# Splitting keys and queries into bf16 parts at other times, in a four-layer transformer kernel

**Trace summary.** How to read it: one execution, slowest core, us unless ns; L and a number is a source line. 1 busy time by engine, 2 the same in 40 slices (tenths; PEclk the granted TensorE clock), 3 DMA queues, 4 the chain that set the end, 5 groups by cost and what they waited for, 6 DMA issues and landing times. The chain is left out here.

```text
span 1370.9 us, 45252 instructions
## 1 busy us (share of the span) xinstructions
PE 1057.7 (77%) x17759; PEld 805.2 (59%) x17759; DVE 883.1 (64%) x2194; ACT 662.9 (48%) x1633; POOL 545.5 (40%) x997
## 2 busy tenths in 40 slices
PE   5698897999769997799807999984689974776640
PEld 4377786566447776489803777763368764444430
DVE  5677776555849886643364566757679857973325
ACT  4366575222448785166602455552558774442210
POOL 2566420100457620442164455210577410367860
PEclk9799999999969998899956899997789985885555
DMA  7654401910346503033215443201556421503338
GB/s 227 191 174 150 151 5 35 311 37 1 108 161 219 196 4 140 27 95 87 73 42 193 147 133 127 77 3 62 170 182 200 134 60 49 215 13 53 51 38 306
DMA packets 116638, 159.28 MB, mean 116 GB/s; under 512 B 15632, under 2 KB 93520, under 8 KB 115664
## 3 DMA queue, kind: packets, MB, share of 16 engines
q1 hardware_dynamic: 108240, 146.97, 32.4%
q0 software_dynamic: 8192, 9.45, 3.5%
HBM read 106.76 MB, written 49.59 MB: 114 GB/s over the span
## 5 line engine op out<-in xcount | busy, mean ns | idle before, releaser
L619 DVE TENSOR_REDUCE a_m<-psum 128x4 f32<-128x512 f32 x512 | 328.7, 683 | 138.2 <-PE psum L517 65.5
L661 ACT ACTIVATE a_pt<-psum 128x512 f32<-128x512 f32 x512 | 294.2, 601 | 164.7 <-PE psum L550 160.9
L509 PE MATMUL psum<-t_q,t_k 32*128 32x128 bf16 x4096 | 173.6, 221 | 6.7 <-ACT a_pt L661 3.4
L509 PEld LDWEIGHTS psum<-t_q,t_k 32*128 32x128 bf16 x4096 | 124.5, 95 | 55.4 <-issue 33.6
L559 PE MATMUL psum<-a_pt,v_x 128*32 128x128 f32 x4096 | 146.5, 282 | 6.3 <-issue 5.3
L502 PE MATMUL psum<-t_k,t_q 32*128 32x128 bf16 x2048 | 117.1, 226 | 34.6 <-PEq L311 20.6
L559 PEld LDWEIGHTS psum<-a_pt,v_x 128*32 128x32 f32 x4096 | 108.5, 112 | 23.1 <-issue 9.6
L706 POOL CAST max_parts<-a_m 128x16 bf16<-128x16 f32 x128 | 25.2, 197 | 233.5 <-DVE a_m L619 233.4
L550 PE MATMUL psum<-a_mt,minus_sb 32*128 32x128 bf16 x2048 | 107.7, 220 | 2.4 <-issue 2.1
L502 PEld LDWEIGHTS psum<-t_k,t_q 32*128 32x128 bf16 x2048 | 75.0, 93 | 38.9 <-issue 25.5
L550 PEld LDWEIGHTS psum<-a_mt,minus_sb 32*128 32x128 bf16 x2048 | 78.8, 96 | 17.1 <-issue 4.3
(11 more groups left out here) (282 smaller groups left out, 2580.4 us busy)
## 6 DMA issues: line engine op xcount, KB each, us to landing
t_k<-thirds SPq DMA_DIRECT2D x128, 256.0 KB, 3.8
t_q<-thirds SPq DMA_DIRECT2D x128, 256.0 KB, 4.1
thirds<-gates SPq DMA_DIRECT2D x64, 384.0 KB, 3.2
sum_rows<-zero_row SPq DMA_DIRECT2D x1, 8448.0 KB, 30.7
end_sums<-sum_rows SPq DMA_DIRECT2D x16, 512.0 KB, 10.4
w_up<-in_f_up SPq DMA_DIRECT2D x1, 4096.0 KB, 16.6
slots_x<-zero_row SPq DMA_DIRECT2D x2, 1536.0 KB, 9.9
e_xb<-slots_x SPq DMA_DIRECT2D x48, 64.0 KB
```

What stands on the lines that cost most here:

```text
L509: nc.tensor.matmul(turned_bank[job % 3][:, j * P:(j + 1) * P], keys[r, g % 3, half, j, within(t)], queries[r, g % 3, half, j, within(t)], ...
L619: nc.vector.reduce_max(m[:, t % 2, 4 * r:4 * r + 4], score_bank[job % 3].rearrange("p (h k) -> p h k", h=4), AX).then_inc(maxed, 1)
L661: nc.scalar.activation(pt[:, t % 2, 4 * r:4 * r + 4, :].rearrange("p h q -> p (h q)"), turned_bank[job % 3], ACT.Exp, scale=scale).then_in ...
```

**Old kernel.**

| what | before |
|---|---|
| median of 3 runs | 1376.55 us |
| profiled execution, its own time | 1372.67 us |
| its span | 1370.9 us |
| busy PE / DVE / ACT / POOL | 1057.7 / 883.1 / 662.9 / 545.5 us |
| mean granted TensorE clock | 0.856 |
| POOL, one job of parts: L263, L265, L271, L273 | 0.61, 1.15, 0.61, 1.16 us |
| POOL waiting for DVE's maxima (L706 <- L619) | 233.4 us |
| DMA, issue to landing: store of parts / load of keys / of queries | 3.2 / 3.8 / 4.1 us |

**Computes.**

```python
q = query @ Wq.T + bq            # 16 heads of 8
k = key @ Wk.T + bk
v = value @ Wv.T + bv
scores = jnp.einsum('bhqd,bhkd->bhqk', q, k) / jnp.sqrt(jnp.float32(hd))
attn = jax.nn.softmax(scores, axis=-1)
out = jnp.einsum('bhqk,bhkd->bhqd', attn, v)
...
x = x + _L1_xattn_ref(_layernorm(x, axis=-1), ctx_1024, ctx_1024, ...)
x = x + _L1_ffn_ref(_layernorm(x, axis=-1), ...)
```

**Patch.** The number of first key groups whose parts are made one block earlier is 3, 6, 4 and 6 for layers 0 to 3: in the setup, in the last block of layer 0's feed-forward part, in the block `places` of layer 1's, and in layer 2's. Those blocks also store the parts and wait for the last two stores. The projection makes the next keys (3, 2, 3 and 2 groups) and queries 0, 1 and 2; it loads only keys 0 and 1 and queries 0. Queries 1 are loaded at the start of the attention, where 7, 5, 6 and 5 jobs are left, at fixed steps, two operations in a step.

```diff
+def third_pieces(space):
+    pieces = space[:, 0:3 * GN].bitcast(BF16).rearrange("p (b s n) -> p b s n", b=2, s=3)
+    return pieces, space[:, 3 * GN:4 * GN]
 class Thirds:
-    RING, OPS = 3, 4
+    OPS = 4
-    EARLY = 4
+    RING, PACE, FIRST_KEYS = 3, 2, (3, 6, 4, 6)
+    NEXT_KEYS = (range(3, 6), range(6, 8), range(4, 7), range(6, 8))
+    LATER = (((QUERY, 3, 0), (QUERY, 4, 2), (QUERY, 5, 6), (KEY, 6, 10), (QUERY, 6, 13), (KEY, 7, 16), (QUERY, 7, 19)),
+             ((QUERY, 3, 0), (QUERY, 4, 4), (QUERY, 5, 8), (QUERY, 6, 12), (QUERY, 7, 16)),
...
     def __init__(self, nc, c, layer, own):
-        self.jobs = [(self.KEY, 0), (self.KEY, 1), (self.QUERY, 0), (self.QUERY, 1)]
-        self.jobs += [(side, g) for g in range(2, NG) for side in (self.KEY, self.QUERY)]
+        self.jobs = [(self.KEY, g) for g in self.NEXT_KEYS[layer]] + [(self.QUERY, g) for g in range(self.RING)]
+        self.early = len(self.jobs)
+        self.jobs += [(side, g) for side, g, _ in self.LATER[layer]]
...
+class FirstKeys:
+    def __init__(self, nc, c, layer, space):
+        self.jobs = [(Thirds.KEY, g) for g in range(Thirds.FIRST_KEYS[layer])]
...
+def third_step(nc, c, s, pool, n, k):
     side, g = s.jobs[n]
+    if k == 0:
+        if n >= 2:
+            pool.wait_ge(s.stored[n % 2], 16 * (n // 2))
+        nc.gpsimd.tensor_copy(s.pieces[:, n % 2, 0, :], whole).then_inc(s.made, 1)
...
+def first_keys_sync(nc, c, s, sp):
+    for n in range(len(s.jobs)):
+        thirds_store(nc, c, s, sp, n)
+    for n in (len(s.jobs) - 2, len(s.jobs) - 1):
+        thirds_stored(s, sp, n)
 # project, sync
-            thirds_store(nc, c, thirds, sp, 0)
-            thirds_store(nc, c, thirds, sp, 1)
-            thirds_load(nc, c, thirds, sp, 0)
-            thirds_load(nc, c, thirds, sp, 1)
-            for n in range(2, thirds.EARLY):
+            thirds_load(nc, c, thirds, sp, thirds.KEY, 0)
+            for n in range(thirds.early - 3):
                 thirds_store(nc, c, thirds, sp, n)
-                thirds_load(nc, c, thirds, sp, n)
+                if n == 0:
+                    thirds_load(nc, c, thirds, sp, thirds.KEY, 1)
+            thirds_store(nc, c, thirds, sp, thirds.early - 3)
+            thirds_load(nc, c, thirds, sp, thirds.QUERY, 0)
+            thirds_store(nc, c, thirds, sp, thirds.early - 2)
 # project, gpsimd
-            for n in range(thirds.EARLY):
-                if n >= 2:
-                    pool.wait_ge(q_ready, n - 1)
-                thirds_first(nc, c, thirds, pool, n)
-                thirds_rest(nc, c, thirds, pool, n)
+            for n in range(thirds.early):
+                side, g = thirds.jobs[n]
+                if side == thirds.QUERY:
+                    pool.wait_ge(q_ready, g + 1)
+                elif layer < 2 and g >= EARLY:
+                    pool.wait_ge(keys.k_kept, g - EARLY + 1)
+                for k in range(thirds.OPS):
+                    third_step(nc, c, thirds, pool, n, k)
 # attend, sync
+            thirds_load(nc, c, thirds, sp, thirds.QUERY, 1)
+            thirds_store(nc, c, thirds, sp, thirds.early - 1)
+            thirds_load(nc, c, thirds, sp, thirds.KEY, 2)
+            thirds_load(nc, c, thirds, sp, thirds.QUERY, 2)
...
 # attend, gpsimd
-            thirds_first(nc, c, thirds, pool, thirds.EARLY)
-            thirds_rest(nc, c, thirds, pool, thirds.EARLY)
             for i in range(NT + 2):
                 parts(i - 1)
                 spread_values(i - 2)
-                n = thirds.EARLY + 1 + i // 2
-                if n < len(thirds.jobs):
-                    (thirds_rest if i % 2 else thirds_first)(nc, c, thirds, pool, n)
+                for n, (_, _, start) in enumerate(thirds.LATER[layer], thirds.early):
+                    for k in range(thirds.OPS):
+                        if i == start + k // thirds.PACE:
+                            third_step(nc, c, thirds, pool, n, k)
 # places and layer 2's feed-forward part, gpsimd (in layer 0's: one job after each of groups 1 to 6;
 # in the setup: each job after its k_kept)
+            for n in range(len(split.jobs)):
+                for k in range(Thirds.OPS):
+                    third_step(nc, c, split, pool, n, k)
 # all four blocks, sync, after the block's own DMAs
+            first_keys_sync(nc, c, split, sp)
```

More of the change, by code:

```diff
@@ L232, in context_vector @@
     nc.vector.tensor_tensor(c.keys[s.layer][:, g * GN:(g + 1) * GN], s.rot[:, 0], s.rot[:, 1], ALU.add).then_inc(s.k_ready, 1)
+def third_pieces(space):
+    pieces = space[:, 0:3 * GN].bitcast(BF16).rearrange("p (b s n) -> p b s n", b=2, s=3)
+    return pieces, space[:, 3 * GN:4 * GN]
 class Thirds:
     QUERY, KEY = 0, 1
-    RING, OPS = 3, 4
+    OPS = 4
     SLOTS = (((0, 0), (0, 1), (1, 2), (1, 2)), ((0, 2), (1, 2), (0, 0), (1, 1)))
-    EARLY = 4
-    def __init__(self, nc, c, layer, own):
-        self.layer = layer
-        self.jobs = [(self.KEY, 0), (self.KEY, 1), (self.QUERY, 0), (self.QUERY, 1)]
-        self.jobs += [(side, g) for g in range(2, NG) for side in (self.KEY, self.QUERY)]
+    RING, PACE, FIRST_KEYS = 3, 2, (3, 6, 4, 6)
+    NEXT_KEYS = (range(3, 6), range(6, 8), range(4, 7), range(6, 8))
+    LATER = (((QUERY, 3, 0), (QUERY, 4, 2), (QUERY, 5, 6), (KEY, 6, 10), (QUERY, 6, 13), (KEY, 7, 16), (QUERY, 7, 19)),
+             ((QUERY, 3, 0), (QUERY, 4, 4), (QUERY, 5, 8), (QUERY, 6, 12), (QUERY, 7, 16)),
+             ((QUERY, 3, 0), (QUERY, 4, 4), (QUERY, 5, 8), (QUERY, 6, 12), (KEY, 7, 16), (QUERY, 7, 20)),
+             ((QUERY, 3, 0), (QUERY, 4, 4), (QUERY, 5, 8), (QUERY, 6, 12), (QUERY, 7, 16)))
+    def __init__(self, nc, c, layer, own):
+        self.layer, self.first_keys = layer, self.FIRST_KEYS[layer]
+        self.jobs = [(self.KEY, g) for g in self.NEXT_KEYS[layer]] + [(self.QUERY, g) for g in range(self.RING)]
+        self.early = len(self.jobs)
+        self.jobs += [(side, g) for side, g, _ in self.LATER[layer]]
+        self.sources = (c.qT, c.keys[layer])
         self.made, *self.stored = semaphores(nc, c, f"t{layer}", "made st0 st1")
@@ L251, in __init__ @@
             q=([P, self.RING, 2, 4, GN], BF16), k=([P, self.RING, 2, 4, GN], BF16))))
[L252 to L257, removed]
-    side, g = s.jobs[n]
-    whole = (c.qT, c.keys[s.layer])[side][:, g * GN:(g + 1) * GN]
-    if n >= 2:
[L262 to L265, removed]
@@ L268, in thirds_rest, with number @@
[L268 to L274, removed]
+        self.pieces, self.rest = third_pieces(c.gates.rearrange("p t e -> p (t e)"))
+    def number(self, side, g):
+        return self.jobs.index((side, g))
@@ new lines @@
+class FirstKeys:
+    def __init__(self, nc, c, layer, space):
+        self.jobs = [(Thirds.KEY, g) for g in range(Thirds.FIRST_KEYS[layer])]
+        self.sources = (None, c.keys[layer])
+        self.made, *self.stored = semaphores(nc, c, f"f{layer}", "made st0 st1")
+        self.pieces, self.rest = third_pieces(space)
+def third_step(nc, c, s, pool, n, k):
+    side, g = s.jobs[n]
+    whole = s.sources[side][:, g * GN:(g + 1) * GN]
+    if k == 0:
+        if n >= 2:
+            pool.wait_ge(s.stored[n % 2], 16 * (n // 2))
+        nc.gpsimd.tensor_copy(s.pieces[:, n % 2, 0, :], whole).then_inc(s.made, 1)
+    else:
+        pool.wait_ge(s.made, 4 * n + k)
+    if k == 1:
+        nc.gpsimd.tensor_tensor(s.rest, whole, s.pieces[:, n % 2, 0, :], ALU.subtract).then_inc(s.made, 1)
+    if k == 2:
+        nc.gpsimd.tensor_copy(s.pieces[:, n % 2, 1, :], s.rest).then_inc(s.made, 1)
+    if k == 3:
+        nc.gpsimd.tensor_tensor(s.pieces[:, n % 2, 2, :], s.rest, s.pieces[:, n % 2, 1, :],
+                                ALU.subtract).then_inc(s.made, 1)
@@ L277, in thirds_store, with thirds_stored, thirds_load @@
 def thirds_store(nc, c, s, sp, n):
     side, g = s.jobs[n]
-    sp.wait_ge(s.made, s.OPS * (n + 1))
+    sp.wait_ge(s.made, 4 * (n + 1))
     sp.dma_start(c.thirds[side][g].rearrange("s m j n -> (m j) s n"), s.pieces[:, n % 2]).then_inc(s.stored[n % 2], 16)
-def thirds_load(nc, c, s, sp, n, turned_jobs=None):
-    side, g = s.jobs[n]
+def thirds_stored(s, sp, n):
     sp.wait_ge(s.stored[n % 2], 16 * (n // 2 + 1))
-    if g >= s.RING:
-        sp.wait_ge(turned_jobs, 4 * GT * (g - s.RING + 1))
+def thirds_load(nc, c, s, sp, side, g):
+    if side == s.QUERY or g >= s.first_keys:
+        thirds_stored(s, sp, s.number(side, g))
@@ L324, in _ @@
         def _(sp):
-            thirds_store(nc, c, thirds, sp, 0)
-            thirds_store(nc, c, thirds, sp, 1)
-            thirds_load(nc, c, thirds, sp, 0)
-            thirds_load(nc, c, thirds, sp, 1)
-            for n in range(2, thirds.EARLY):
-                thirds_store(nc, c, thirds, sp, n)
-                thirds_load(nc, c, thirds, sp, n)
+            thirds_load(nc, c, thirds, sp, thirds.KEY, 0)
+            for n in range(thirds.early - 3):
+                thirds_store(nc, c, thirds, sp, n)
+                if n == 0:
[3 more added lines that the diff above has]
```

(36 more changed lines are left out.)

**After the run.** The kernel now needs 0.66% more time.

The kernel became slower, by two thirds of a per cent. With the change it takes 1389.61 us (median of 14 runs, 1379.06 to 1404.11), without it 1379.99 us (median of 14, 1373.74 to 1385.57); the ratio is 1.0066, with a 95% interval of 1.0043 to 1.0088. The profiled execution of the change took 1379.06 us, its quickest, and that of before 1372.67 us, so that the two traces are 6.4 us apart where the medians are 9.6 apart. Both traces are quick ones, 10.5 and 7.3 us under the medians of their kernels. The ratio leaves out two runs of the change (1399.94 and 1404.11 us) that fell in a slower state of the chip.

The account below looks back on a forecast made before the run. Block ends waiting for SyncE's chain of stores and loads, and the attention's pace while GpSimd splits, were taken to bound the kernel. Terms of 27 us less and 17 more gave 10 us less: 1366 us, range 1350 to 1383.

Parts of the forecast that it names:

- the gains, of which it counted 27 us: Projections 11 us less, attention starts 7 less, attention tiles beside splitting 9 less: 27 us less.
- The costs of the earlier blocks: Setup 7 us longer, `places` 5, layer 2's feed-forward part 4, layer 0's 1: 17 us more.
- The gain at the starts of the four attentions: Attentions no longer split one and a half jobs ahead of their first maximum: 7 us less in all.
- 2 us less in layer 0's projection, 4.5 less in each of layers 1 and 2: Projections, queries 1's load taken out: GpSimd's jobs or normalization, some 19 us, end the block; none in layer 3; 11 less.
- with half the jobs left I count 3 in layer 0, 3 in layer 1 and 3 in layer 3: Attention: layer 1's tiles take 3.75 us with splitting, 3.33 without; half the jobs remain, so 9 us less in all.
- The way to slower that was named: `places`, layer 2's feed-forward, projections: short VectorE operations pay whole GpSimd ones; 25 us more, 15 less, 1387; slower's chance 0.23.

**Why the prediction was wrong.**

**The main cause.** The change moves GpSimd's splitting of keys, and its stores, into earlier blocks, and lengthens these by more than it brings in the projections and the attentions. The setup became 8.5 us longer, `places` 3.7 and layer 2's feed-forward part 4.8, together 17.0. Taking these costs away in part shows it: with the setup's stores issued among its loads, and the early splitting in the two other blocks cut from 512 to 8 columns, the changed kernel took 1376.83 us and not 1389.61, 0.9968 of the kernel before and not 1.0066. Alone the first brought 4.0 us, which is not clear of the noise, and the second 9.8. The forecast had foreseen these costs; it failed on the gains, of which it counted 27 us where the pair of traces shows 14.

**What the forecast had right.** The costs of the earlier blocks were put at 17 us: 7 for the setup, 5 for `places`, 4 for layer 2's feed-forward part and 1 for layer 0's. The traces show 8.5, 3.7, 4.8 and 1.3, together 18.3, and by the mechanisms named: a third job that waits 9.76 us for a store that SyncE issues behind the setup's loads, and short VectorE operations that wait for whole GpSimd operations. The gain at the starts of the four attentions, where GpSimd no longer splits one and a half jobs before the first maximum, was put at 7 us and is 10.5: the first maxima are split 2.8, 3.4, 1.0 and 3.4 us sooner. In the kernel before, cutting the attention's splitting to 8 columns moved the same starts by 9.0 us, and the whole by 9.0 (4 to 14). That all of it is kept to the attention's end is not shown: in that trace the attentions take 543.6 us from first to last maximum, against 543.3 with full splitting.

**The first step that failed: "2 us less in layer 0's projection, 4.5 less in each of layers 1 and 2".** The load of queries 1 did leave the projection's block. But the forecast let the normalization grow from 16.4 to only some 19 us; it took 22.1 us in layer 0, 21.9 in layer 1 and 22.3 in layer 2, with TensorE and ScalarE behind it, and so became what ends the block. In these layers GpSimd's jobs were done 5 to 7 us before the block ended, so they did not hold it themselves. The projections gained 1.8 us in all and not 11, layer 2's became 0.8 us longer, and in four more traces with the same projections they took 124.2 to 125.9 us where the kernel before took 124.3: nothing was gained. With the projections' splitting cut to 8 columns and all stores, loads and waits kept, a normalizing operation took a median of 342 ns and not 634, the four projections 99.4 us and not 122.5, and the kernel 1366.84 us. Before, the other engines had done layer 0's block at 49.2 us and SyncE at 54.0: its chain was the wait that ended last, and the normalization with what follows it stood 5 us behind, less than the 5.7 us that it grew by. The Trainium skill, "SBUF — State Buffer", section "SBUF: two separate sides", describes the port pair that GpSimd and VectorE share as an exclusive lock held for a whole instruction. The trace agrees: beside GpSimd's operations of 1.15 us one normalizing operation takes up to 1.32 us, alone at most 0.36.

**The second step that failed: "with half the jobs left I count 3 in layer 0, 3 in layer 1 and 3 in layer 3".** It took the slower pace beside the splitting, 3.75 us for a tile against 3.33, for the splitting's price. The loads of keys and queries from DRAM run in the same tiles. With splitting cut to 8 columns in the kernel before, layer 1 had 78 maxima in 74 us, with full splitting 79. With the loads of groups 3 to 7 cut to 16 columns in the changed kernel it had 85, a tile took 3.37 us, and the whole took 1368.37 us. The change moves as many loads as before, and the pace stayed: from the split of the first maxima to the last maximum the four attentions took 1.7 us less in the pair of traces and not 9. Even that may be chance. From first to last maximum they took 543.3 us in the one trace of before, and 531.1, 541.1, 538.4, 544.2 and 539.3 in five traces with the changed attention (the change, and the four kernels that alter only other blocks). The change's own trace is the quickest of the five, so what the attentions gain, starts included, may be much less than the pair of traces shows. In layer 0 the loads explain little, and what sets its pace stays open.

**The sum.** Forecast were 27 less and 17 more. Measured in the pair of traces are 14.1 less (10.50, 1.83 and 1.72) and 17.0 more in the setup and the two other blocks. With 3.4 more in the rest (1.3 of it in layer 0's feed-forward part) that makes the 6.4 us between them. The medians lie 9.6 us apart; the missing 3 are not explained. They are less than what the attentions vary by from one trace to the next, and the change's trace is the quickest of its 14 runs. The way to slower that was named, short operations of VectorE that pay whole GpSimd operations while the pace is set elsewhere, is what happened in the main, with 14 less where it had 15. That its 1387 us lie close to the 1389.61 measured is in part luck: it counted 25 more where 20.4 were measured, and 8.5 of these are the setup's, which come from a late store and not from VectorE's operations.

**What to carry to other kernels.**

Work moved to an idle engine is free only where nothing else waits for what it holds: before filling GpSimd's idle time, look whether VectorE is what ends that block, and how its operations between SBUF tiles last beside a working GpSimd. When a wait that ends a block is taken out, price what comes second with the new load on it, not as it stood before. And when a pace is slower "beside" some work, list everything that runs in those tiles; here, in layers 1 and 3, the loads were to blame and not the splitting. A store that a buffer's reuse hangs on belongs ahead of loads that nobody awaits yet.

**What the runs showed of the hardware.**

- VectorE's operations of 0.17 us on 16 columns took up to 1.08 us beside GpSimd's of 0.6 to 1.3 us; over the kernel the same 2194 instructions were busy 23.5 us longer, with only 5.3 us more of busy GpSimd. It is the overlap that costs, not the amount.
- A store issued at 19.75 us behind the setup's loads let its buffer go at 26.5; the same store issued at 13.32, before most of them, let it go at 19.3. With as many bytes to move the setup ended 4.2 us sooner, half of what the change had cost it. The third store, issued right behind the last loads at 23.07 us, held the block for 6.0 us; in the change its part was made at 30.3 us, long after the loads were issued, and the block ended 3.0 us later. The Trainium skill, "DMA: Bandwidth & Descriptors", section "Queues, rings and completion order", says that each DMA engine takes one issuer's descriptors in the order of the ring; by that rule a store waits for the loads issued before it, and the 6.0 us against 3.0 fit that.
- The loads from DRAM slow an attention in which nothing seems to wait for them: 85 maxima in 74 us with them cut to 16 columns, 79 with them whole. TensorE's idle stretches that nothing in the profile releases, up to 2.3 us long in the change, sum to 4.2 us in layer 1's attention and 3.9 in layer 3's, and with the loads cut there are none in either. In layer 2 they are under 1 us either way. Whether the loads delay TensorE's instructions or something else was not tested.
